# GpSimd's row scatters spread over the attention batches, two masks of the last batch on VectorE, and the first expert loads reordered

### What is the reference?

```python
def attn(h):                      # h = layernorm(x); 16 heads, 16 features, chunks of 64
    q, k, v = h @ Wq, h @ Wk, h @ Wv        # q scaled by 16 ** -0.5
    # within and across chunks: weights (q . k) ** 2, causal; o = sum(w v) / (sum(w) + 1e-5)
    return o @ Wo
x = x + attn(layernorm(x))
s = softmax(layernorm(x) @ gate_w + gate_b)          # top 2 of 8 experts
for i in range(8):                # h = layernorm(x)
    wi = weight of expert i where it is among the top two, else 0
    y = relu(h * wi @ w1[i] + b1[i]) @ w2[i] + b2[i]
    out = where(wi > 0, y, out)
x = x + out
```

### Which lines change?

GpSimd scatters the first half of a batch behind the first mask of a period and the second half behind the third scores; in periods with a second norm the second mask moves behind both. Toward the end, waits on `scored` stand before three scatters. The first and third mask of batch Z go to VectorE, with a semaphore of their own, and its list there is reordered: `norm2_stats(B)` and `norm2_stats(C)` stand later. TensorE waits for the new semaphore in `weigh_last`. SyncE loads one matrix ahead of the first rows in place of two, and the following ones each one place later.

```diff
@@ -289,6 +289,7 @@
         scored = sem("scored")
         squared = sem("squared")
         masked = sem("masked")
+        masked_last = sem("masked_last")
         av_done = sem("av_done")
         u_ready = sem("u_ready")
         den_step = sem("den_step")
@@ -452,13 +453,13 @@
 
             e = experts(sp, 0)
             row = loaded(sp, row_i[0][0:1, 0:WAVE], E * REGION)
-            for t in range(2):
-                load_w1(t, e[t])
+            load_w1(0, e[0])
             sp.wait_ge(rows_out[0], 16 * EARLY * PT)
             for t in range(WAVE):
                 load_rows(t, row[t])
-                if t in (1, 2, 4, 6):
-                    load_w1(t // 2 + 2, e[t // 2 + 2])
+                if t in (1, 2, 3, 5, 7):
+                    n = t if t < 3 else t // 2 + 2
+                    load_w1(n, e[n])
             for t in range(W1, WAVE):
                 load_w1(t, e[t])
 
@@ -652,6 +653,10 @@
             nc.gpsimd.memset(base[:, :], -float(REGION))
             nc.gpsimd.iota(number1_i[:, :], pattern=[[1, E]], base=1, channel_multiplier=0)
             nc.gpsimd.iota(tile_i[:, :], pattern=[[1, WIDE]], base=0, channel_multiplier=0).then_inc(pool_step, 1)
+
+            def behind_scores(b, u):
+
+                pool.wait_ge(scored, NU * b + u + 1)
 
             def mask(b, u):
 
@@ -733,23 +738,32 @@
                 if pair_of(p, -2) is not None and p > PAIR:
                     norm1_root(p + 2, slice(p + 2, p + 2 + PAIR))
                 mask(core, 0)
+                if send is not None:
+                    scatter(send, [0])
                 if logits is not None:
                     norm2_root(logits)
-                mask(core, 1)
+                else:
+                    mask(core, 1)
                 if send is not None:
-                    scatter(send)
+                    behind_scores(core, 2)
+                    scatter(send, [1])
+                if logits is not None:
+                    mask(core, 1)
                 mask(core, 2)
 
             scatter(NB - 7, [0])
             mask(C, 0)
             scatter(NB - 7, [1])
             mask(C, 1)
+            behind_scores(C, 2)
             scatter(NB - 6, [0])
             mask(C, 2)
+            behind_scores(Z, 0)
             scatter(NB - 6, [1])
-            scatter(NB - 5)
-            for u in range(NU):
-                mask(Z, u)
+            scatter(NB - 5, [0])
+            behind_scores(Z, 1)
+            scatter(NB - 5, [1])
+            mask(Z, 1)
             norm2_root(LAST - 1)
             e = experts(pool, 0)
             for t in range(3):
@@ -1159,16 +1173,23 @@
             tiles_packed(first)
             table_done(first, 0, tile_row)
 
+            def mask_last(u):
+                dve.wait_ge(squared, NU * Z + u + 1)
+                own = diagonal(Z, u)
+                nc.vector.tensor_tensor(own, own, not_after(own), ALU.mult).then_inc(masked_last, 1)
+
             residual(B)
+            spread(C)
+            mask_last(0)
+            divide(C)
+            mask_last(2)
             norm2_stats(B)
-            spread(C)
-            divide(C)
             first_left(first)
             residual(C)
-            norm2_stats(C)
             e = experts(dve, 0)
             spread(Z)
             divide(Z)
+            norm2_stats(C)
 
             def relu_high(t, e):
                 dve.wait_ge(up_done, t + 1)
@@ -1291,6 +1312,21 @@
 
             both = list(pieces(1))
 
+            def weigh_last():
+
+                pe.wait_ge(v_ready, NB)
+                pe.wait_ge(u_ready, Z)
+                pe.wait_ge(masked_last, 1)
+                for piece in pieces(0):
+                    weigh_piece(Z, 0, *piece)
+                pe.wait_ge(masked, NU * Z + 1)
+                weigh_piece(Z, 1, *both[0])
+                project_o(C)
+                pe.wait_ge(masked_last, 2)
+                for piece in pieces(2):
+                    weigh_piece(Z, 2, *piece)
+                weigh_piece(Z, 1, *both[1]).then_inc(av_done, 1)
+
             def weigh_first(b):
                 pe.wait_ge(v_ready, b + 1)
                 if b == 0:
@@ -1465,9 +1501,7 @@
             weigh_second(C)
             score(Z, 1)
             score(Z, 2)
-            weigh_first(Z)
-            project_o(C)
-            weigh_second(Z)
+            weigh_last()
 
             def transpose_xw(t):
                 pe.wait_ge(xw_ready, t + 1)
```

### Where does the old version spend its time?

The page is one execution under the profiler, slowest core; times in us unless marked ns, Lnnn a source line. Parts: engine busy times, 40 slices in busy tenths (PEclk is TensorE's granted clock), DMA queues, the critical chain, the costliest instruction groups (busy, mean ns, idle before and its releaser), DMA issues.

```text
span 242.9 us, 9353 instructions
## 1 busy us (share of the span) xinstructions
PE 228.7 (94%) x3248; PEld 187.0 (77%) x3248; DVE 171.3 (71%) x709; ACT 170.0 (70%) x331; POOL 178.9 (74%) x188
## 2 busy tenths in 40 slices
PE   7898999999999999999999998679999999999992
PEld 2576777777777777777777766469998999999992
DVE  4894565887887887887785789768885555655561
ACT  2479778779778779779779666467757566655640
POOL 6677459658989979989988998936887776544554
PEclk9999999999999999999999999999999999999998
DMA  4799999999992000000000001486963599976210
GB/s 137 209 268 329 357 357 361 356 355 358 356 326 77 25 3 26 24 2 25 25 3 26 25 24 34 122 221 165 299 194 101 147 273 300 247 200 192 91 36 9
DMA packets 31710, 40.61 MB, mean 167 GB/s; under 512 B 3586, under 2 KB 24484, under 8 KB 31664
## 3 DMA queue, kind: packets, MB, share of 16 engines
q1 hardware_dynamic: 29392, 35.76, 48.3%
q0 software_dynamic: 2272, 4.25, 5.1%
HBM read 17.98 MB, written 22.48 MB: 167 GB/s over the span
## 4 chain that ended last, share of the span: by engine, by line
PE 82%; ACT 7%; DVE 4%; issue 2%; SPq 2%; DMA 1%; POOL 1%; ACTq 0%; POOLq 0%
PE sc L1255 35%; PE av L1255 25%; PE p L1255 18%; ACT scores L499 6%; PE p L1258 4%; DMA xr<-expert_rows 1%; SPq L383 1%; POOL out L725 1%; DVE xn L784 1%; SPq L445 0%; ACT xw L603 0%; DVE ntile_i L1019 0%; DVE u_sb L846 0%; ACT hT L616 0%; SPq L450 0%
## 5 line engine op out<-in xcount | busy, mean ns | idle before, releaser
L499 ACT ACTIVATE scores<-sc 128x1792 f32<-128x1792 f32 (+1 forms) x48 | 76.5, 1593 | 26.9 <-PE sc L1255 25.9
L660 POOL TENSOR_TENSOR scores<-scores,causal 128x768 f32<-128x768 f32 (+1 forms) x48 | 78.9, 1646 | 19.8 <-ACT scores L499 19.3
L1255 PEld LDWEIGHTS sc<-q_sb,k_sb 32*128 32x128 f32 x1024 | 41.0, 185 | 20.6 <-ACT scores L499 14.0
L725 POOL DMA_INDIRECT out<-y_sb,xr x39 | 38.3, 982 | 24.0 <-DVE y_sb L1195 18.8
L1255 PE MATMUL sc<-q_sb,k_sb 32*128 32x128 f32 (+3 forms) x1024 | 52.7, 328 | 3.4 <-ACT scores L499 2.2
L616 ACT ACTIVATE hT<-sc,b_sb 128x128 f32<-128x128 f32 x92 | 28.1, 365 | 27.5 <-PE sc L1255 26.5
L1255 PE MATMUL sc<-xwT,w_t 128*128 128x128 f32 x312 | 41.3, 276 | 0.0
L1255 PE MATMUL av<-scores,v_ext 128*32 128x256 f32 (+3 forms) x1024 | 38.7, 301 | 1.8 <-POOL scores L660 1.5
L1255 PEld LDWEIGHTS sc<-xwT,w_t 128*128 128x128 f32 x312 | 38.0, 192 | 0.0
L686 POOL DMA_INDIRECT expert_rows<-rows,slot_i x32 | 31.9, 997 | 7.8 <-issue 6.9
L1255 PEld LDWEIGHTS av<-scores,v_ext 128*32 128x32 f32 x1024 | 25.5, 110 | 12.1 <-issue 4.3
(11 more groups left out here) (197 smaller groups left out, 334.3 us busy)
## 6 DMA issues: line engine op xcount, KB each, us to landing
expert_rows<-pad_rows SPq DMA_DIRECT2D x11, 1572.0 KB, 19.2
w_t<-in_L_ffn_w SPq DMA_DIRECT2D x39, 256.0 KB, 3.9
xr<-expert_rows SPq DMA_DIRECT2D x39, 65.5 KB, 3.2
rows<-in_L_attn_hidden_states SPq DMA_DIRECT2D x16, 128.0 KB, 2.7
out<-y_sb,xr POOLq DMA_INDIRECT x39, 3.4
b_sb<-in_L_ffn_b SPq DMA_DIRECT2D x1, 512.0 KB, 6.5
expert_rows<-rows,slot_i POOLq DMA_INDIRECT x32, 2.5
wk_sb<-in_L_attn_Wk SPq DMA_DIRECT2D x1, 128.0 KB, 2.4
```

The source lines that it names most:

```text
L499: nc.scalar.activation(unit(b, u)[:, :, :], sc[:, :, 0:WIDTH[u]], ACT.Square, scale=Q_SCALE).then_inc(squared, 1)
L660: nc.gpsimd.tensor_tensor(own, own, not_after(own), ALU.mult).then_inc(masked, 1)
L725: nc.gpsimd.indirect_dma_start(out=out.rearrange("b l d -> (b l) d"), out_offset=bass.IndirectOffsetOnAxis(ap=xr[t % XR][:, IDCOL:IDCOL + ...
L1255: return nc.tensor.matmul(o, lhsT=l, rhs=r, start=start, stop=stop)
```

### What were the times without the change?

| what | value |
|---|---|
| time, median of 3 runs | 245.4 us (245.34 to 245.68) |
| the profiled execution's own time | 244.61 us |
| its span in the profile | 242.9 us |
| mean granted TensorE clock | 0.997 |
| PE, DVE, ACT, POOL busy | 94%, 71%, 70%, 74% |
| chain that ended last | PE 82%, ACT 7%, DVE 4%, issue 2%, SyncE's queue 2% |

### Faster or slower?

New time over old: 1.0172, so slower.

| what | before | after |
|---|---|---|
| time, median of 10 runs | 245.0 us (243.66 to 246.1) | 249.45 us (246.96 to 251.57) |
| ratio after / before | | 1.0172, 95% interval 1.0137 to 1.0207 |
| the profiled execution's own time | 244.61 us | 250.35 us |
| its span | 242.9 us | 248.6 us |
| mean granted TensorE clock | 0.997 | 0.992 |

The account below looks back on a forecast made before the run. The prediction took TensorE to bound the kernel, alternating with ScalarE in the attention and nearly solid in the expert tiles. With zero for the steady periods, 245.4 - 0.7 + 0.15 = 244.85, say 244.8 us, range 244.2 to 245.7.

Parts of the forecast that it names:

- In the steady periods the moved scatter finds slack, and counts zero: Steady attention periods: TensorE and ScalarE alternate in the chain, so a scatter of about 1 us moved within the period costs zero.
- The norm's root, which now stands behind a scatter: Steady attention periods: given no term of its own; nothing of the change there was taken to lie on the path, zero.
- The rows go out one matrix issue earlier and are no longer last: Passage to the expert tiles: the second tile's rows, landed at 159.01 before, should no longer be last before the up projection.
- The third mask on VectorE costs 0.95 us and is done 0.9 us earlier: Last batch: VectorE's mask of 768 elements takes 0.95 us, done near 156.4, so the last weighing starts 0.9 us earlier.
- The first transpose then waits for the table's remainder, and the first up projection comes 0.7 us earlier: Passage: VectorE's table remainder releases TensorE's first transpose at about 158.2, against 158.9; first up projection 0.7 us earlier.
- The last batch's division comes about as late as before: VectorE's last division and routing come as late as before or a little later, giving back some 0.1 to 0.2 us.
- From there TensorE is nearly solid and keeps the lead: Expert tiles: from the first up projection TensorE is nearly solid to the end and keeps the lead won at the passage.
- The rival that the prediction named: First tiles: VectorE's 1.9 us more of masks hold TensorE over a microsecond, giving 245.9 us; slower by over 0.2% got 0.16.

### Why was the prediction wrong?

**The main cause of the outcome.** GpSimd stood idle for 4.9 us ahead of its first scatter, at about 60 us, in the steady attention periods. Behind it TensorE waited 3.67 us and then ran in part at the lower clock (granted 0.63 from 70 to 73 us and 0.80 from 73 to 76). Two periods of the attention there took 5.03 us more than before. Of the 5.74 us between the two profiled runs, 4.5 had arisen when the attention ended. With the old order put back in the steady periods, all the rest of the change kept, the kernel took 246.06 us against 245.91; with the new order there alone it took 250.24 us (four runs) against 245.91. What GpSimd waits for is the fetch of its next instructions, behind the padding transfers, which keep the DMA engines 90% or more busy up to 75 us (340 and 344 GB/s in the two slices of the page around the gap). No row names this wait; it is inferred. Three results carry that. Twelve tiny memsets ahead of the periods, work that does nothing, removed the gap and brought 245.79 us against 245.91, and the scatter then started at 60.95, so no semaphore held it. The same twelve behind the scatter left the gap at 4.58 us and the time at 250.61 (four runs) against 246.49. And with GpSimd's list untouched but the padding traffic gone from 55 us on, the gap was 1.16 us and the time 245.66 against 246.49. In the instruction queue GpSimd's packet of 8 KB moved with the change from 35 us to 62 us, and by then GpSimd had already stopped.

The Trainium skill, page "Runtime: NRT & Kernel Launch", section "Instruction fetch mechanics", says that an engine's sequencer fetches its instructions in blocks through a DMA queue of its own while it executes the current one, and that the cost of a block boundary is "mostly hidden". The traces agree that instructions come in blocks over the DMA engines while an engine works; they show two queue names for all engines together (packets of 16 KB on q8, of 8 KB on q14). At this place the fetch was not hidden: 4.9 us in the open beside saturated transfers, and 1.16 us beside nearly idle ones.

Point by point:

- *In the steady periods the moved scatter finds slack, and counts zero.* This is the step that failed: the term was 0, and the two periods around the gap took 5.03 us more. The order of work in a period was read rightly: in the kernel with the twelve memsets ahead the new order stands and costs nothing, 0.9967 of before (0.9929 to 1.0004). What was left out is what the list of instructions itself can cost. The page before shows the conditions: DMA engines full in the slices up to 75 us, and a queue of kind "instruction" that goes over the same engines. It does not show where the fetch of the new list will fall.
- *The norm's root, which now stands behind a scatter.* The zero for the steady periods held it too, without a reason of its own. Root, routing, `raw_x` and key projection follow each other, so of the 4.9 us, 3.67 reached TensorE.
- *The rows go out one matrix issue earlier and are no longer last.* Half right. The second tile's rows were issued 1.44 us after the start of the last squaring, against 2.02, but ScalarE still waited 0.84 us for them, and the first up projection followed ScalarE by 0.92 us as before.
- *The third mask on VectorE costs 0.95 us and is done 0.9 us earlier.* Right: 0.96 us, and the last weighing started 0.89 us earlier relative to the squaring it depends on.
- *The first transpose then waits for the table's remainder, and the first up projection comes 0.7 us earlier.* The transpose at 162.59 is released by `tile_row_b`, as said, and the projection came 0.79 us earlier. But that is what the second tile's rows gained, not the table, so the closeness of the number is in part luck. With the old period order put back the rows came sooner, the table's remainder did hold the projection, and it came 0.63 us earlier (5.58 us after the start of the last squaring, against 6.21).
- *The last batch's division comes about as late as before.* Right: its last transpose ended 7.42 us after the start of the last squaring, against 7.31 (transpose of the divided values).
- *From there TensorE is nearly solid and keeps the lead.* Wrong. The stage of the 39 tiles took 74.65 us before and 75.5 to 76.9 us in six kernels with the new passage, among others with waits for the seventh tile's matrix (1.62 us) or for the second wave's rows (0.72 us ahead of a transpose, the tile 1.2 us later). So at the last tile the kernel after was 1.25 us behind the kernel before, counted from the first squaring of the last batch. That the reordered lists of SyncE and VectorE do this is likely but was not tested. Over ten runs the passage was worth nothing that could be told: ratio 1.0005 (0.9970 to 1.0040) with the steady periods in the old order.

The rival that the prediction named, VectorE so late that it holds the first tiles, is not what made the kernel slower; most of the loss lies some 90 us earlier.

**Open.** Which instruction sets off a fetch was not found. GpSimd's list is the same in the kernels before and after up to the first scatter at 60 us, and yet the packet came at 35 us in one and at 62 us in the other; so the count of instructions ahead is not the whole rule. Where the scatter stood three instructions later, or twelve, the packet came at 35 or 21 us, in time. It was also not tried which part of the new passage delays the tiles: SyncE's order, the later `norm2_stats`, or chance between runs. There is one profiled run for each kernel.

### What carries over to other kernels?

Where an engine's idle time is put down to "issue" for microseconds although every semaphore it waits for is up, look at the instruction queues in the list of transfers, and test with a few instructions that do nothing ahead of the place, and the same ones behind it. Beside saturated transfers, keep an engine whose result is needed soon from standing at such a place, or keep the transfers below saturation: with these inputs about 8 of the 40.6 MB that the kernel moves were padding that could be left out. A lead won at the passage between two stages only counts if the loads of the next stage come earlier too; ask of each which wait comes next.

### What did the runs show of the hardware?

- Ahead of its first scatter GpSimd stood idle 4.6 to 4.9 us in three kernels while the DMA engines moved 319 to 342 GB/s, and 1.2 us when they moved 11 GB/s. By the experiments this is a fetch of instructions. It shows as "issue" ahead of the next instruction and as a packet of 8 KB in an instruction queue.
- Twelve memsets of one column, or one period's order, moved GpSimd's packet between 21, 35 and 62 us.
- Beside the padding the first two scatters of the kernel before landed 7.2 us after their issue (median), against 2.5 us for all scatters.
- After 3.67 us without work TensorE's granted clock was at the lower level (1.2 GHz) in part of the stretches from 70 to 76 us (0.63 and 0.80): 64 weighing matmuls took 3.35 us in place of 2.38.
